# A transformer block's opening: the first step over both token tiles at once, constant products between the turns, low parts on VectorE, and the branch's constants packed beside its weights

**Profile.** The page is one execution under the profiler, slowest core; times in us unless marked ns, Lnnn a source line. Parts: engine busy times, 40 slices in busy tenths (PEclk is TensorE's granted clock), DMA queues, the critical chain, the costliest instruction groups (busy, mean ns, idle before and its releaser), DMA issues.

```text
span 82.5 us, 1292 instructions; the slowest of 8 cores (75.9 to 82.5 us)
## 1 busy us (share of the span) xinstructions
PE 76.8 (93%) x488; PEld 71.2 (86%) x488; DVE 55.9 (68%) x94; ACT 36.2 (44%) x63; POOL 11.4 (14%) x23
## 2 busy tenths in 40 slices
PE   4993799999999999999999999999999999999960
PEld 4982799999999898999999999999988888888950
DVE  0046949305718579878889879867988999558740
ACT  6003950007237468388666683929281180201200
POOL 3033851900000000000000000000000000360800
PEclk9999955555579999999999999999999999999997
DMA  1879959999999979896989831000000000000051
GB/s 33 243 151 330 329 142 347 358 344 317 259 239 328 326 259 315 173 309 165 306 212 295 235 78 43 0 0 0 0 0 0 0 0 0 0 8 0 0 191 64
DMA packets 5334, 13.20 MB, mean 160 GB/s; under 512 B 848, under 2 KB 1104, under 8 KB 5200
## 3 DMA queue, kind: packets, MB, share of 16 engines
q1 hardware_dynamic: 5328, 13.11, 53.9%
HBM read 12.59 MB, written 0.52 MB: 159 GB/s over the span
## 4 chain that ended last, share of the span: by engine, by line
PE 87%; DMA 4%; DVE 2%; ACT 1%; POOL 1%; issue 1%
PE gu_bank L445 37%; PE sum_bank L387 28%; PE gu_bank L483 7%; PE sum_bank L403 6%; PE gu_bank L403 5%; DMA X<-x 4%; PE turn_bank L394 3%; DVE bn L524 1%; ACT xT_hi L294 1%; POOL rstd L265 1%; DVE xhat L624 1%; ACT gu_w L301 1%; DVE out_sb L669 1%; PE gu_bank L394 0%; POOL var_eps L262 0%
## 5 line engine op out<-in xcount | busy, mean ns | idle before, releaser
L445 PE MATMUL gu_bank<-xT_hi,gu_w 128*128 128x256 f32 x160 | 24.1, 297 | 0.0
L445 PEld LDWEIGHTS gu_bank<-xT_hi,gu_w 128*128 128x128 f32 x160 | 22.6, 205 | 0.6
L387 PE MATMUL sum_bank<-down_w,hT 128*128 128x512 f32 x60 | 15.5, 393 | 0.0
L543 DVE TENSOR_TENSOR gu_w<-gu_raw,gu_w 128x1024 fp32r<-128x1024 f32 x10 | 12.2, 1224 | 3.0 <-ACT gu_w L312 3.0
L445 PE MATMUL gu_bank<-xT_lo,gu_w 128*128 128x256 f32 x80 | 13.5, 293 | 0.0
L387 PEld LDWEIGHTS sum_bank<-down_w,hT 128*128 128x128 f32 x60 | 10.8, 189 | 1.9
L330 ACT ACTIVATE silu_gate<-gu_bank 128x256 f32<-128x256 f32 x10 | 3.8, 384 | 18.5 <-PE gu_bank L445 11.8
L445 PEld LDWEIGHTS gu_bank<-xT_lo,gu_w 128*128 128x128 f32 x80 | 11.8, 205 | 0.0
L312 ACT ACTIVATE gu_w<-gu_raw 128x1024 fp32r<-128x1024 f32 x10 | 10.5, 1047 | 1.1 <-DMA gu_raw<-pairs 1.0
L387 PE MATMUL sum_bank<-fuse_w,rT 128*128 128x512 f32 x42 | 10.1, 392 | 0.0
L262 POOL TENSOR_TENSOR var_eps<-mean_var,eps 128x1 f32<-128x1 f32 x4 | 0.8, 192 | 62.6 <-DVE mean_var L526 62.6
(11 more groups left out here) (63 smaller groups left out, 90.4 us busy)
## 6 DMA issues: line engine op xcount, KB each, us to landing
gu_raw<-pairs SPq DMA_DIRECT2D x13, 512.0 KB, 10.1
third_raw<-thirds SPq DMA_DIRECT2D x11, 256.0 KB, 9.2
q_val<-q_w SPq DMA_DIRECT2D x1, 1024.0 KB, 8.2
X<-x SPq DMA_DIRECT2D x2, 256.0 KB, 3.4
gu_raw<-pairs SPq DMA_DIRECT2D x2, 256.0 KB, 5.8
q_zero<-q_zeros SPq DMA_DIRECT2D x1, 256.0 KB, 8.6
q_scale<-q_scales SPq DMA_DIRECT2D x1, 256.0 KB, 11.2
bias_sb<-bias SPq DMA_DIRECT2D x1, 256.0 KB, 11.1
```

Source lines behind the costliest of these rows:

```text
L387: mm = pe.matmul(ps, a, b, start=(first and j == 0), stop=(last and j == len(pairs) - 1))
L445: mm = pe.matmul(dst, gu_w[:, slot, part, col:col + P], xT[:, k, :], start=(t == 0 and k == 0), stop=(t == 2 and k == K - 1))
L543: dve.tensor_tensor(lo, gu_raw[:, i % GU_RAW_SLOTS, :], hi.bitcast(F32), ALU.subtract) \
```

**Timings so far.**

- time, median of 3 runs: 84.1 us (84.08 to 84.17)
- the profiled execution: time, span of its slowest core: 84.29 us, 82.5 us
- spans of the 8 cores: 75.9 to 82.5 us
- TensorE matmul busy, share of the span: 76.8 us, 93%
- VectorE, ScalarE, GpSimd busy: 55.9, 36.2, 11.4 us
- the chain that ended last: TensorE's share: 87%

**Computes.**

```python
h = layernorm(x)                                  # x: [4, 512, 512] f32
approx_up = h @ up_w.T;  delta = h @ gate_w.T - local_point
out = approx_up @ local_approx_output.T
for m in 1..6:                                    # powers of delta
    d = exp(m * log|delta| - discount[m-1]) * (sign(delta) if m odd)
    out += (d * approx_up * (|delta| <= 2.5 if m > 4)) @ fuse_weight[:, :, m-1].T
out += (silu(h @ ffn_gate_w.T) * (h @ ffn_up_w.T)) @ ffn_down_w.T    # 1248 hidden units
x = x + out
x = x + layernorm(x) @ dequantized(qweight, scales, zeros).T + bias
```

**Change tried.** Step 0 now waits for both turned tiles and runs 24 matmuls of 256 columns. Constant products, now 512 columns wide, run in small groups: seven at the start, then between the waits for x, for its statistics and for its normalization, and after the turns. VectorE writes step 0's low weight parts instead of GpSimd, and ScalarE copies both turned tiles. `local_point` and the discounts come in the block of the branch's weights, in place of two transfers of their own.

```diff
-WARM_PRODUCTS = 46
-
-
-def block_kernel(nc, x, pairs, thirds, local_point, discount, q_w, q_scales, q_zeros, bias, out):
+WARM_COLUMNS = 512
+
+
+WARM_START, WARM_STATS, WARM_NORM, WARM_ROUND = 7, 3, 2, 3
...
-            return (sum_bank[1], 0) if s == 0 else (gu_bank[s % GU_BANKS], T)
+            return (turn_bank[1], 0) if s == 1 else (gu_bank[s % GU_BANKS], T)
...
+                    if i - GU_RAW_SLOTS == BRANCH_STEP:
+                        sp.wait_ge(point_copied, 1)
+                        sp.wait_ge(minus_disc_ready, 1)
+                if i == BRANCH_STEP:
+                    sp.dma_start(gu_raw[:, slot, :], branch[:, :]).then_inc(gu_loaded[slot], 16)
+                else:
+                    sp.dma_start(gu_raw[:, slot, 0:GUW], pairs[i - (i > BRANCH_STEP), :, :]) \
+                        .then_inc(gu_loaded[slot], 16)
...
-                if i == 2:
-                    sp.dma_start(lp[:, :], local_point.unsqueeze(1)).then_inc(point_loaded, 16)
-                    sp.dma_start(disc[:, :], discount.unsqueeze(0).to_broadcast([P, POWERS - 1])) \
-                        .then_inc(discount_loaded, 16)
...
-            for half in range(2):
-                pool.wait_ge(gu_hi, half + 1)
-                cols = slice(half * H, (half + 1) * H)
-                pool.tensor_tensor(gu_w[:, 0, 1, cols], gu_raw[:, 0, cols], gu_w[:, 0, 0, cols].bitcast(F32),
-                                   ALU.subtract).then_inc(first_gu_lo, 1)
-
-
-            pool.wait_ge(discount_loaded, 16)
-            pool.tensor_scalar(minus_disc[:, :], disc[:, :], -1.0, None, ALU.mult).then_inc(minus_disc_ready, 1)
+            pool.wait_ge(gu_loaded[BRANCH_STEP], 16)
+            pool.tensor_copy(lp[:, :], gu_raw[:, BRANCH_STEP, POINT:DISCOUNT]).then_inc(point_copied, 1)
+            pool.tensor_scalar(minus_disc[:, :], gu_raw[:, BRANCH_STEP, DISCOUNT:RAW_W], -1.0, None, ALU.mult) \
+                .then_inc(minus_disc_ready, 1)
...
+            first_gu_hi(0)
             split_turned(0, 0)
-            for half in range(2):
-                first_gu_hi(half)
+            split_turned(0, 1)
+            first_gu_hi(1)
             split_gu(1)
...
-            def first_term(i, half, part, xT, first, last):
-
-                ps = (gu_bank[0], up_bank(0)[0])[half]
+            def warm_up(n):
+
+                for _ in range(n):
+                    pe.matmul(gu_bank[1][:, 0:WARM_COLUMNS], warm[:, 0:P], warm[:, :], start=True, stop=True)
+
+            def half_term(s, half, part, xT, first, last):
+
+                bank, at = up_bank(s) if half else (gu_bank[s % GU_BANKS], 0)
                 for k in range(K):
                     col = half * H + k * P
-                    mm = pe.matmul(ps[:, token_tile(i)], gu_w[:, 0, part, col:col + P], xT[:, k, token_tile(i)],
+                    mm = pe.matmul(bank[:, at:at + T], gu_w[:, s % GU_SLOTS, part, col:col + P], xT[:, k, :],
                                    start=(first and k == 0), stop=(last and k == K - 1))
                 return mm
 
+            def first_turns():
+                for i in range(TILES):
+                    pe.wait_ge(x_loaded[i], 16)
+                    warm_up(WARM_STATS)
+                    pe.wait_ge(mean_ready, i + 1)
+                pe.wait_ge(rstd_ready, 1)
+                warm_up(WARM_NORM)
+                turn(0, 0)
+                pe.wait_ge(rstd_ready, 2)
+                warm_up(WARM_NORM)
+                turn(0, 1)
+                warm_up(WARM_ROUND)
+
             def first_gate_up():
-                pe.wait_ge(xT_hi_ready[0][0], 1)
+                for p in range(len(FIRST)):
+                    pe.wait_ge(xT_hi_ready[0][p], 1)
                 pe.wait_ge(gu_hi, 1)
-                first_term(0, 0, 0, xT_hi, True, False)
-                pe.wait_ge(xT_lo_ready[0], 1)
-                first_term(0, 0, 0, xT_lo, False, False)
+                half_term(0, 0, 0, xT_hi, True, False)
+                pe.wait_ge(first_gu_lo, 1)
+                half_term(0, 0, 1, xT_hi, False, False)
+                pe.wait_ge(xT_lo_ready[0], 2)
+                half_term(0, 0, 0, xT_lo, False, True)
                 pe.wait_ge(gu_hi, 2)
-                first_term(0, 1, 0, xT_hi, True, False)
-                turn(0, 1)
-                first_term(0, 1, 0, xT_lo, False, False)
-                pe.wait_ge(first_gu_lo, 1)
-                first_term(0, 0, 1, xT_hi, False, True)
+                half_term(0, 1, 0, xT_hi, True, False)
+                half_term(0, 1, 0, xT_lo, False, False)
                 pe.wait_ge(first_gu_lo, 2)
-                first_term(0, 1, 1, xT_hi, False, True)
-                pe.wait_ge(xT_hi_ready[0][1], 1)
+                half_term(0, 1, 1, xT_hi, False, True).then_inc(gu_done, 1)
+
+            def second_gate_up():
+
+                pe.wait_ge(gu_hi, gu_hi_count(1))
                 for half in range(2):
-                    first_term(1, half, 0, xT_hi, True, False)
-                    first_term(1, half, 1, xT_hi, False, False)
-                pe.wait_ge(xT_lo_ready[0], 2)
+                    half_term(1, half, 0, xT_hi, True, False)
                 for half in range(2):
-                    mm = first_term(1, half, 0, xT_lo, False, True)
+                    half_term(1, half, 0, xT_lo, False, False)
+                pe.wait_ge(gu_lo, 1)
+                for half in range(2):
+                    mm = half_term(1, half, 1, xT_hi, False, True)
                 mm.then_inc(gu_done, 1)
...
-            for _ in range(WARM_PRODUCTS):
-                pe.matmul(gu_bank[0][:, 0:P], warm[:, :], warm[:, :], start=True, stop=True)
+            warm_up(WARM_START)
             pe.wait_ge(ident_ready, 1)
-            turn(0, 0)
+            first_turns()
             first_gate_up()
-            for s in range(STEPS + DOWN_LAG):
-                if 0 < s < STEPS:
+            second_gate_up()
+            for s in range(2, STEPS + DOWN_LAG):
+                if s < STEPS:
                     gate_up(s)
-                f = chunk_of(s - DOWN_LAG) if s >= DOWN_LAG else None
+                f = chunk_of(s - DOWN_LAG)
...
+            def first_gu_split(half):
+                dve.wait_ge(gu_hi, half + 1)
+                cols = slice(half * H, (half + 1) * H)
+                dve.tensor_tensor(gu_w[:, 0, 1, cols], gu_raw[:, 0, cols], gu_w[:, 0, 0, cols].bitcast(F32),
+                                  ALU.subtract).then_inc(first_gu_lo, 1)
...
-                if i == 0:
-                    first_norm(0)
-            split_turned(0, 0)
-            first_norm(1)
-            i, k, ks, bank = FIRST[1]
-            dve.wait_ge(turned[0], 2)
-            dve.tensor_copy(xT_hi[:, k:k + ks, token_tile(i)],
-                            bank[:, 0:ks * P].rearrange("p (k n) -> p k n", k=ks)) \
-                .then_inc(xT_hi_ready[0][1], 1)
-            split_turned(0, 1)
+            for i in range(TILES):
+                first_norm(i)
+            first_gu_split(0)
+            for i in range(TILES):
+                split_turned(0, i)
+            first_gu_split(1)
             split_gu(1)
```

More of the change, by code:

```diff
@@ L39, with block_kernel @@
 BRANCH_STEP = 2
-WARM_PRODUCTS = 46
-def block_kernel(nc, x, pairs, thirds, local_point, discount, q_w, q_scales, q_zeros, bias, out):
+WARM_COLUMNS = 512
+WARM_START, WARM_STATS, WARM_NORM, WARM_ROUND = 7, 3, 2, 3
+def block_kernel(nc, x, pairs, branch, thirds, q_w, q_scales, q_zeros, bias, out):
     T, H = x.shape
@@ L46, in block_kernel @@
     K = H // P
-    POWERS = discount.shape[0] + 1
-    PAIRS = pairs.shape[0]
+    GUW = 2 * H
+    POINT, DISCOUNT = GUW, GUW + 1
+    RAW_W = branch.shape[1]
+    POWERS = RAW_W - DISCOUNT + 1
+    PAIRS = pairs.shape[0] + 1
     STEPS = thirds.shape[0]
@@ L51, in block_kernel @@
     LAST_CHUNK = FFN_CHUNKS - 1
-    GUW = 2 * H
     assert H == 512 and TILES == 2 and POWERS == 1 + 2 * (PAIRS - STEPS)
@@ L77, in block_kernel @@
         xT_lo = sb("xT_lo", [P, K, T], F32R)
-        gu_raw = sb("gu_raw", [P, GU_RAW_SLOTS, GUW], F32)
+        gu_raw = sb("gu_raw", [P, GU_RAW_SLOTS, RAW_W], F32)
         third_raw = sb("third_raw", [P, THIRD_RAW_SLOTS, H], F32)
@@ L97, in block_kernel @@
         ident = sb("ident", [P, P], F32)
-        warm = sb("warm", [P, P], BF16)
+        warm = sb("warm", [P, WARM_COLUMNS], BF16)
         x1_sum = sb("x1_sum", [P, TILES], F32)
@@ L107, in block_kernel @@
         lp = sb("lp", [P, 1], F32)
-        disc = sb("disc", [P, POWERS - 1], F32)
         minus_disc = sb("minus_disc", [P, POWERS - 1], F32)
@@ L124, in block_kernel @@
         x_loaded = [sem(f"x_loaded{i}") for i in range(TILES)]
-        discount_loaded = sem("discount_loaded")
-        point_loaded = sem("point_loaded")
+        point_copied = sem("point_copied")
         silu_set = sem("silu_set")
@@ L214, in load_gu @@
                         sp.wait_ge(gu_lo, i - GU_RAW_SLOTS)
-                sp.dma_start(gu_raw[:, slot, :], pairs[i, :, :]).then_inc(gu_loaded[slot], 16)
```

(15 more changed lines are left out.)

**Predicted.** TensorE was taken as the bound (87% of the chain of waits), its clock falling on seven of eight cores. 75.9 - 2.5 = 73.4 us undisturbed, about 74.0 slowest; with 1.8 between span and time, 75.8 us, range 74.4 to 81.0.

**Effect.** Run time went down by 10.1%.

The changed kernel takes 75.48 us (75.31 to 76.23) against 84.13 us: ratio 0.8991, 95% interval 0.8914 to 0.9067.

What follows compares the result with a forecast made beforehand.

Steps and rivals of the forecast that it cites:

- The products between the turns hold the clock: Around the two turns: 512-column constant products fill the holes, every core keeps its clock; of 6.6 us some 0.3 remains.
- If the clock falls on a core all the same, the time is 81 us: Clock still falling on one core at about 10 us: the shorter first step still gains about 3 us, giving 81.
- An undisturbed core gains about 2.5 us: First step, 24 matmuls of 256 columns from near 8.7 us: step 1 ends near 14.5 us plus waits, against 17.30.
- Later steps pass this on: Steps after step 1: they run at TensorE's pace and pass on the opening's gain of about 2.5 us.
- the constants' ride: Transfer of local_point and the discounts with the branch's weights: only shortens waits, no gain of its own in the sum.
- A hole before x arrives could drop the clock early: Opening: seven first products end before x, a hole over a microsecond drops the clock, 85.5 us; slower given 0.06.

**Why the prediction was right, and which terms were off.**

The forecast was 75.8 us and 75.48 us came. The main cause is TensorE's clock. Before, on seven of eight cores, it fell to half 9 to 11 us into the span, on core 0 after a stretch in which TensorE worked 0.63 of 1.70 us, and stayed there until 20 to 24 us; a core that fell ended up to 6.6 us behind one that did not (82.5 against 75.9 us). In the changed kernel every core of every measured execution reads at least 0.996, the spans of the profiled one are 73.0 to 73.6 us, and the time went from 84.13 to 75.48 us.

- *The products between the turns hold the clock.* Right. With these products alone put into the kernel before, it took 78.1 to 78.6 us, and all cores held; that is about 6 of the 8.7 us gained. It is not a guarantee: in one further execution one core of eight still fell, after a hole of 1.19 us at a later place, and the time was 83.3 us. With only the two transfers of the constants put back into the changed kernel, one core read 0.978 in one execution, of 77.98 us. Why core 2 held its clock before, with a like hole, isn't known.
- *If the clock falls on a core all the same, the time is 81 us.* Wrong: the price of a fall was taken from the old step 0. In the changed kernel no core fell, so the forecast didn't rest on it. With everything changed except the constant products, the clock fell on 16 of 24 cores, and the time was still only 77.6 to 78.8 us. In that kernel the clock came back while step 0's own 256-column matmuls ran, at 12.7 to 16.2 us. Before, step 0's back-to-back f32 matmuls of 128 columns ran for over 8 us on core 0 without its coming back, and on the seven cores it rose only 2 to 5 us into step 1. Sixteen extra 256-column products put into the middle of the old step 0 brought it back at about 18 us on core 0 and made the kernel no slower (ratio 0.998). So the new form of step 0 is a second cure for the same loss, not just fewer matmuls. The constant products alone gave about 6 us. All the rest alone gave 6 to 7, of which 2.3 are what an undisturbed core gains anyway. Together they give 8.7, since either leaves the other little of that loss to remove.
- *An undisturbed core gains about 2.5 us.* The sum was right by luck, its parts were not: the opening gained 0.9 us less than forecast, and a gain of about 0.65 us that was not forecast made up for most of that. Core 2 went from 75.9 to 73.6 us, 2.3 us. The 48 products of the first two steps took 5.85 us (10.00 to 15.85) where 5.8 was forecast: at full clock an f32 product of 256 columns takes 0.12 us against 0.11 for one of 128, so half as many cost half. But they started at 10.0 us and not at 8.7 (9.4 to 10.0 on the eight cores). ScalarE copies the first weights and then both turned tiles, on core 2 from 7.93 to 9.90 us. On six cores these copies run back to back from the weights' arrival to the start. On core 2 the last one also waited 0.26 us for tile 1's turn, behind constant products and the late second tile of x (5.93 us). So step 1 ends 1.6 us sooner (17.45 to 15.85 us), not 2.5.
- *Later steps pass this on; the constants' ride (local_point and the discounts in the block of the branch's weights) only shortens waits.* Wrong by the rest, about 0.65 us: a term that the forecast put at nothing. Each of the nine later steps takes 2.80 us and not 2.87, and the place of the tiles does at least the larger part of it: the wider slots for raw weights move the tiles behind them by 196 bytes. With the slots back at 1024 columns, and the two transfers with them, the step took 2.87 us again and the kernel 76.4 to 76.9 us; with a pad of 60 bytes and nothing else changed the step took 2.84 us. Why a place is faster isn't known. Of the tiles these products read, only the split weights (`gu_w`) are among the moved; whether it is they that do it wasn't tried.
- *A hole before x arrives could drop the clock early.* It did not come about. The seven products at the start ran at half rate, about 0.43 us each, so that they lasted until about 4.4 us; on core 2 the next three followed without a gap, up to 5.90 us.

What GpSimd's relief of step 0's low weight parts is worth alone was not tried; on core 2 the 48 products of steps 0 and 1 ran without a wait, so it can only have moved their start.

**What to carry to other kernels.**

Where a core's span differs from another's, read each core's granted clock in windows first, and ask twice: what was TensorE doing before it fell, and what was it doing when it came back. A busy TensorE is not enough: f32 matmuls of 128 columns back to back left it at half clock here, and work added in a wider form paid for itself. And compare a step's time at equal clock before and after a change of tile sizes: a later tile's address can move every step by 2 per cent (2.87 to 2.80 us).

**What was not expected of the hardware.**

At the start the clock column reads 1.00 while the products run at half rate. The timeline of the changed kernel's core 2 has ten constant products of 512 columns in 4.45 us, and later three of the same in 0.81 us:

```profile
1.45 4.45 PE L404 MATMUL gu_bank<-warm 128*128 128x512 bf16 x10 [1.45 <-DVE warm L658]
...
9.11 0.81 PE L404 MATMUL gu_bank<-warm 128*128 128x512 bf16 x3
```

The weight loads between the first ones start 0.43 us apart (2.27, 2.70 and 3.13 us), whereas the chain of waits gives the later three 0.65 us, 0.22 each. So the column is to be checked against durations before its first change. The Trainium skill says in "TensorE: Matmul & The Clock Gate", Part 1, that the throttled state is the default and activity releases it; the 0.43 and 0.22 us agree.

The same part says that the warm-up is a budget of time and not a number of matmuls. The runs here differ: on core 0 before, 8.5 us of f32 matmuls of 128 columns without a gap, from 10.2 to 18.7 us, left the clock at 0.50, and in the kernel with sixteen wide products added it rose 2.6 us after the first of these. It isn't the 128 columns alone: the 46 constant products of the kernel before are as narrow, but bf16, and on its core 2 they sped up while they ran:

```profile
1.04:3.00 1.96, 1.96 (x19) 1.96 (x20) 1.00 0.59 136
...
4.50:5.26 0.76, 0.76 (x14) 0.59 (x11) 1.00 1.00 318
```

These windows count the constant products alone (matmuls, weight loads, then granted clock, DMA share, GB/s): 0.10 us each at first, 0.05 us each at the end. What sets the f32 ones apart wasn't tried; at half clock they run at 0.21 us each, twice as far apart.
